# A three-stream software pipeline for the experts of a two-layer network: fewer banks, no empty matmuls, new turn orders

## The chip, the cores and the metric

The kernel runs on one core of one Trainium2 chip. Each engine (TensorE, called PE in the profile; VectorE, DVE; ScalarE, ACT; GpSimd, POOL; SyncE, SP) works through its own queue of instructions strictly in order, and semaphores tie the queues together. The metric is the device time of one launch in microseconds (us), the median over the runs shown; lower is better.

## The reference, cut to what matters

Sixteen images, each 256 tokens of 128 features, pass through two layers with two blocks each. Every block reads a normalised, shifted and scaled copy of the image and adds its gated result back:

```
h = layernorm(x) * (1 + ca) + sa;  x = x + ga * selective_scan(h)          # block a
h = layernorm(x) * (1 + cb) + sb;  x = x + gb * routed_experts(h)          # block b
h = layernorm(x) * (1 + ca) + sa;  x = x + ga * gated_delta_rule(h)        # block c
h = layernorm(x) * (1 + cb) + sb;  x = x + gb * attention_and_experts(h)   # block d
```

Block a is a recurrence over the tokens with 256 channels of 16 states. Block b has eight small experts and a shared one. Block c is a recurrence of 8 heads with keys of 128 and values of 32, computed in two chunks of 128 tokens: a triangular matrix per head and chunk is inverted in five doubling levels, then applied. Block d is one-head attention, then a softmax gate over eight experts of 128 to 512 to 128 features, all of them used:

```
gates = softmax(x @ Wg + bg)
hmid  = relu(einsum('bsh,ehd->bsed', x, W1) + b1)     # "up"
eout  = einsum('bsed,edh->bseh', hmid, W2) + b2       # "down"
x     = x + einsum('bse,bseh->bsh', gates, eout)      # "mix"
```

The images are independent of one another. All arithmetic that matters here is in 32-bit floats.

## The kernel before

The work of an image is a chain of named steps, each with a part on one or several engines. Steps that begin with a_, b_, c_ and d_ belong to the four blocks; the inversion's steps are lev_T (a transpose on DVE), lev_Z (PE product, DVE mask) and lev_TT (PE product, ACT copy into the tile that the next level reads), for five levels and two chunks. The lists SCAN, ROUTED, PROJECT make the first half of an image, PAIRS, INVERT, APPLY, ATTEND, EXPERTS the second.

The kernel overlaps two images. follow() issues, on every engine by itself, the first half of image 0, then a loop of 15 rounds in which the first half of image i and the second half of image i-1 are interleaved, then the second half of image 15. The order inside a round is a hand-written string per engine, TURNS: each letter takes the next step of the first half (x) or of the second (y). No scheduler moves anything: an instruction that waits holds everything behind it on its engine.

The places that the change and the prediction touch, with lines of the profile:

- The scan of block a, eight steps a_scan and a_read. DVE multiplies the spread input (L1382, called drive), runs the recurrence (L1394) and multiplies by the spread output row (L1402). PE spreads the rows over the partitions (L868): a_scan(st) of PE makes the row B that drive st+1 needs, a_read(st) the row C that read st+1 needs, and a_read also sums an earlier step's result (L891). ACT makes the decay factors of a step with four exponentials (L667), and may do so for step st only after recurrence st-2.
- The inversion: PE products at L1024, DVE transposes at L1563 and L1566, DVE masks at L1570, ACT copies at L749. Each chunk has two banks: Z products go to bank 3 or 4, TT products to bank 5 or 6.
- The solve with the inverse, c_R to c_kS: short PE, ACT, DVE hand-overs (L1065, L1073, L1082, L1599, L1606, L1052).
- Block b's chain from the scan's result to its own residual: a_y, a_res, b_norm to b_res.
- c_beta (L1480 is its first instruction) and c_proj (DVE convolutions, L1519), which follow it, and c_scales behind them.
- The experts, d_up (PE L1188, relu on ACT L796), d_down (PE L1198), d_mix (DVE L1695): up products use banks 3 and 4, down products banks 6 and 7, so the relu of one half of an expert runs beside the next up product.
- keep_warm (L1044): 50 matmuls a round on constants whose result nobody reads, put ahead of steps where PE would idle.

The tile inv holds the inversion, then the solve, then attention and the experts' hidden values, one after the other, since one image at a time is in that half.

Of the kernel before, what the change touches and what calls it, by code (L numbers as in the profile page):

```python
# [13 lines left out]
P = 128  # L14
T = 256
# [88 lines left out]
for lv in range(len(LEVELS)):  # L104
    INVERT += [("lev_Z", lv, ch) for ch in range(TILES)] + [("lev_TT", lv, ch) for ch in range(TILES)]
    if lv + 1 < len(LEVELS):
# [6 lines left out]
          ("d_prob",), ("d_turn_p",), ("d_av",), ("d_a",), ("d_xx",), ("d_gates",), ("d_gsub",), ("d_up", 0, 0),  # L113
          ("d_gexp",), ("d_up", 0, 1), ("d_gnorm",), ("d_turn_g",), ("d_yinit",)]
# [9 lines left out]
FIRST_HALF = SCAN + ROUTED + PROJECT  # L124
SECOND_HALF = PAIRS + INVERT + APPLY + ATTEND + EXPERTS

# [38 lines left out]
def build(nc, a, out, NB):  # L165
    with ExitStack() as ctx:
# [83 lines left out]
        x.append(xn[1])  # L250
# [103 lines left out]
        gy_loaded = sig("gates1_loaded", 16)  # L354
# [92 lines left out]

        def follow(eng, turns, steps):


            first = [step for step in FIRST_HALF if step[0] in steps]
            second = [step for step in SECOND_HALF if step[0] in steps]
            for name, *args in first:
                steps[name](0, *args)
            with eng.Fori(1, NB) as i:
                at = {"x": 0, "y": 0}
                for half in turns:
                    name, *args = (first if half == "x" else second)[at[half]]
                    at[half] += 1
                    steps[name](i if half == "x" else i - 1, *args)  # L460
            assert at == {"x": len(first), "y": len(second)}
            for name, *args in second:
                steps[name](NB - 1, *args)
# [3 lines left out]
        def _(sp_):  # L467
# [40 lines left out]
            for i in (NB - 2, NB - 1):  # L508
# [3 lines left out]
                if i == NB - 2:  # L512
                    load_gates(NB - 1, 1, gy_loaded)
# [3 lines left out]
        def _(g):  # L517
# [1235 lines left out]
```

## Time and profile before

| what | us |
|---|---|
| median of 3 runs (lowest, highest) | 2813.87 (2811.92, 2821.78) |
| span of the profiled execution | 2813.2 |
| PE busy, of the span | 2441.0 (87%) |
| DVE busy, of the span | 2212.7 (79%) |
| ACT busy, of the span | 1200.1 (43%) |
| POOL busy, of the span | 549.1 (20%) |
| PE busy in the matmuls without data (L1044) | 272.1 |

The profile is one execution, and its span lies 0.7 us under the median of the timed runs. Busy time counts an engine's own instructions; waiting on a semaphore is not busy. PE's busy time includes the empty matmuls. The same pattern recurs in each of the 15 rounds, so a round is the unit in which this kernel is read.

### The profile page before, as it was taken

The numbers are of one execution on the slowest core, as the hardware profiler recorded it, in microseconds if no ns is written. First come the engines' busy times: TensorE is split into PE (matmuls) and PEld (weight loads), VectorE is DVE, ScalarE is ACT, GpSimd is POOL, SyncE is SP. The second block draws the span as 40 slices with busy tenths as digits, with TensorE's granted clock in tenths as the row PEclk, the third lists the DMA queues.
The fourth block names the chain that finished last, engine by engine and source line by source line (L and its number), as shares of the span: only waits on it lengthen the run. The fifth ranks groups of instructions, "written<-read, shape, count | busy, mean of one in ns | idle before, by whom it ended". The sixth has DMA issues, their size and how long they took to land.

```text
span 2813.2 us, 61085 instructions
## 1 busy us (share of the span) xinstructions
PE 2441.0 (87%) x22584; PEld 1893.0 (67%) x22584; DVE 2212.7 (79%) x5136; ACT 1200.1 (43%) x2697; POOL 549.1 (20%) x497
## 2 busy tenths in 40 slices
PE   3688989888898988989888898988989889898997
PEld 2466768667686766768667586766758667686776
DVE  6677897878879887787878879887887978879742
ACT  3332536344353543436444353543536444253512
POOL 2122221122222022121112222022121112222010
PEclk7789999999999999999999999999999999999998
DMA  4000000000000000000000000000000000000000
GB/s 132 4 2 3 7 4 1 8 3 8 3 7 2 3 8 3 7 3 4 5 3 8 3 7 2 3 8 3 7 3 5 4 3 8 3 7 2 1 6 3
DMA packets 24835, 21.46 MB, mean 8 GB/s; under 512 B 7218, under 2 KB 21571, under 8 KB 24531
## 3 DMA queue, kind: packets, MB, share of 16 engines
q1 hardware_dynamic: 24530, 17.26, 2.2%
q8 instruction: 208, 3.41, 0.5%
q14 instruction: 97, 0.79, 0.1%
HBM read 15.13 MB, written 2.13 MB: 6 GB/s over the span
## 4 chain that ended last, share of the span: by engine, by line
PE 32%; issue 32%; DVE 27%; POOL 4%; ACT 2%; DVEq 0%; POOLq 0%; ACTq 0%
DVE wide L1382 4%; DVE wide L1394 3%; PE banks L891 3%; PE banks L1198 3%; PE banks L1024 3%; PE banks L1188 3%; DVE wide L1402 3%; PE banks L1016 2%; PE banks L1052 2%; DVE inv L1570 2%; PE banks L1005 2%; DVE inv L1566 2%; PE banks L963 1%; PE banks L1065 1%; DVE inv L1557 1%
## 5 line engine op out<-in xcount | busy, mean ns | idle before, releaser
L1519 DVE SCALAR_TENSOR_TENSOR wide<-pad,conv,wide 128x256 f32<-128x256 f32 x864 | 370.0, 496 | 0.0
L561 POOL TENSOR_TENSOR wide<-wide 128x512 f32<-128x512 f32 x128 | 188.3, 1471 | 832.0 <-DVE wide L1402 472.0
L1394 DVE TENSOR_TENSOR_SCAN wide<-wide 128x1024 f32<-128x1024 f32 x128 | 292.9, 2288 | 1.9 <-ACT wide L667 0.3
L667 ACT ACTIVATE wide<-small,a_neg 128x255 f32<-128x255 f32 x512 | 216.0, 496 | 173.9 <-DVE wide L1394 173.0
L1044 PE MATMUL banks<-hideb,identb 128*128 128x512 bf16 x800 | 272.1, 403 | 0.0
L1188 PE MATMUL banks<-inv,up 128*128 128x256 f32 x1024 | 264.5, 387 | 0.0
L1198 PE MATMUL banks<-down,inv 128*128 128x128 f32 x2048 | 256.5, 276 | 0.0
L1198 PEld LDWEIGHTS banks<-down,inv 128*128 128x128 f32 x2048 | 248.7, 192 | 5.0
L796 ACT ACTIVATE inv<-banks,up1b 128x256 f32<-128x256 f32 x512 | 214.0, 480 | 52.0 <-PE banks L1188 51.5
L1024 PEld LDWEIGHTS banks<-inv,mats 64*64 64x64 f32 x5120 | 168.3, 139 | 63.9 <-issue 62.1
L1024 PEld LDWEIGHTS banks<-inv 64*64 64x64 f32 x5120 | 159.5, 135 | 67.4 <-issue 65.3
L1024 PE MATMUL banks<-inv,mats 64*64 64x64 f32 x5120 | 187.5, 226 | 19.6 <-DVE inv L1563 19.5
L1024 PE MATMUL banks<-inv 64*64 64x64 f32 x5120 | 173.1, 220 | 30.8 <-DVE inv L1570 30.2
L749 ACT COPY inv<-banks 128x512 f32<-128x512 f32 x160 | 91.1, 578 | 247.1 <-DVE inv L1566 225.0
L1188 PEld LDWEIGHTS banks<-inv,up 128*128 128x128 f32 x1024 | 181.4, 191 | 17.6
L1382 DVE TENSOR_TENSOR wide<-banks,small 128x1024 f32<-128x1024 f32 x128 | 153.7, 1201 | 11.1 <-PE banks L868 10.8
L868 PE MATMUL banks<-bc,sel3b 96*128 96x256 bf16 x512 | 99.6, 289 | 66.6 <-DVE wide L1402 33.5
L1695 DVE SCALAR_TENSOR_TENSOR inv<-banks,gt,inv 128x128 f32<-128x128 f32 x256 | 77.7, 345 | 100.9 <-PE banks L1198 99.1
L1402 DVE TENSOR_TENSOR wide<-banks,wide 128x1024 f32<-128x1024 f32 x128 | 155.7, 1216 | 1.0
L632 ACT ACTIVATE hT_x<-banks,shift_scale 128x256 f32<-128x256 f32 x48 | 27.1, 564 | 285.6 <-PE banks L832 282.5
L537 POOL TENSOR_TENSOR vscale<-vscale,expo 128x16 f32<-128x16 f32 x16 | 46.3, 2894 | 506.7 <-DVE rq L1528 506.7
L972 PEld LDWEIGHTS banks<-ones_col,wide 128*128 128x128 f32 x1024 | 138.6, 200 | 9.6 <-issue 2.8
(280 smaller groups left out, 4933.4 us busy)
## 6 DMA issues: line engine op xcount, KB each, us to landing
gates_bc<-gate_rows SPq DMA_DIRECT2D x32, 128.0 KB, 2.9
x<-in_x SPq DMA_DIRECT2D x16, 128.0 KB, 2.1
up<-in_W SPq DMA_DIRECT2D x1, 2048.0 KB
out<-xn_y SPq DMA_DIRECT2D x16, 128.0 KB, 2.1
wide<-in_wmod SPq DMA_DIRECT2D x2, 384.0 KB, 5.6
con<-in_con SPq DMA_DIRECT2D x1, 724.0 KB, 4.7
w_k<-in_Wk SPq DMA_DIRECT2D x1, 512.0 KB
w_q<-in_Wq SPq DMA_DIRECT2D x1, 512.0 KB
```

The costliest lines, as they stand in the source:

```text
L561: g.tensor_tensor(ypart[p % 2], r[:, 0:512], r[:, 512:1024], ALU.add).then_inc(a_yp.h, 1)
L667: last = s.activation(decay[st % 2][:, at + 1:at + T], dt[:, c, 1:T], ACT.Exp, scale=a_neg[:, c, st * SG + q:st * SG + q + 1])
L796: s.activation(hm[e % 2][:, m, :], bank(3 + half, T, q * T), ACT.Relu, bias=up1b[:, HB1 * e + m:HB1 * e + m + 1]).then_inc(d_hid.h, 1)
L972: last = t.matmul(bank(2, 1, (kind * TILES + ch) * NH + m), sq[m % 2][:, kind, ch * P:(ch + 1) * P], ones_col[:], start=True, stop=True)
L1024: last = t.matmul(PS[a:b, out, h * HALF:(h + 1) * HALF], weights(h, a, b), values(h, a, b), start=True, stop=True)
L1044: t.matmul(bank(bk), identb[:], hideb[:].unsqueeze(1).broadcast_to([P, HG, P]), start=True, stop=True)
L1188: last = t.matmul(bank(3 + half, T, q * T), up1[:, e, m * P:(m + 1) * P], xxT, start=True, stop=True)
L1198: last = t.matmul(bank(bk, D, j * D), hm[e % 2][:, m, j * P:(j + 1) * P], down1[:, HB1 * e + m, :], start=m == 0, stop=m == HB1 - 1)
L1382: v.tensor_tensor(drive[st % 2].rearrange("p (q c t) -> p q c t", q=SG, c=CB), bank(0).rearrange("p (q t) -> p q t", t=T).unsqueeze(2).bro ...
L1394: v.tensor_tensor_scan(state[st % 2], decay[st % 2], drive[st % 2], 0.0, ALU.mult, ALU.add).then_inc(a_h.h, 1)
L1402: v.tensor_tensor(r, bank(1).rearrange("p (q t) -> p q t", t=T).unsqueeze(2).broadcast_to([P, SG, CB, T]), r, ALU.mult).then_inc(a_rd.h, 1)
L1519: v.scalar_tensor_tensor(dst, src, w, dst, ALU.mult, ALU.add).then_inc(c_conv.h, 1)
```

## The change

Each image's chain is now cut into three parts, a, b and c, at a place of its own on each engine, and a loop round runs part a of image j, part b of image j-1 and part c of image j-2. On DVE part a ends with c_norm2, part b runs from c_beta to c_res, part c from d_norm to the end. Three rounds are written out ahead of the loop, 13 run in it, and two more drain it. So that three images can be under way, hm (the experts' hidden values), gT and x4 get memory of their own, the gate rows are loaded in three pieces, and new waits on the image before guard every shared buffer. The banks are dealt anew: the inversion rotates through banks 3, 4 and 5; the experts have one bank for up (6) and one for down (7). keep_warm and its calls are gone. All four turn strings are new. The diff, cut (of the strings one line each; steps whose bank number alone changes are left out):

```diff
-EXPERTS = [("d_up", 1, 0), ("d_up", 1, 1)]
+EXPERTS = [("d_gates",), ("d_up", 0, 0), ("d_gsub",), ("d_gexp",), ("d_up", 0, 1), ("d_gnorm",), ("d_turn_g",), ("d_yinit",)]
 for e in range(E1):
-    EXPERTS += [("d_down", e, 0), ("d_down", e, 1)]
-    if e + 2 < E1:
-        EXPERTS += [("d_up", e + 2, 0), ("d_up", e + 2, 1)]
+    for half in range(2):
+        if e + 1 < E1:
+            EXPERTS += [("d_up", e + 1, half)]
+        EXPERTS += [("d_down", e, half)]
     EXPERTS += [("d_mix", e)]
...
+CHAIN = SCAN + ROUTED + PROJECT + PAIRS + INVERT + APPLY + ATTEND + EXPERTS
+LAGS = "abc"
+PEEL = len(LAGS)
...
     "gpsimd": (
-        "yyxxyyyyyyxxxxxxxyxyxxyyxyxxx"),
+        "bbbbbbbbbbbccccbcbaabbbbbbbbb"),
...
+        def z_bank(l, ch):
+            return 3 + (4 * l + ch) % 3
+
+        def tt_bank(l, ch):
+            return 3 + (4 * l + 2 + ch) % 3
...
+            def together(j, lags):
+                at = dict.fromkeys(LAGS, 0)
+                for letter in turns:
+                    name, *args = part[letter][at[letter]]
+                    at[letter] += 1
+                    lag = LAGS.index(letter)
+                    if lag in lags:
+                        steps[name](j - lag, *args)
...
+            for j in range(PEEL):
+                together(j, [lag for lag in range(PEEL) if lag <= j])
+            with eng.Fori(PEEL, NB) as j:
+                together(j, range(PEEL))
+            for j in range(NB, NB + PEEL - 1):
+                together(j, [lag for lag in range(PEEL) if j - lag < NB])
...
             def lev_Z(i, l, ch):
-                keep_warm(7, "lev_Z", l, ch)
                 t.wait_ge(c_T.h, c_T.at(i, l * TILES + ch + 1))
+                if l >= 1 and ch == 1:
+                    t.wait_ge(c_TT.h, c_TT.at(i, (l - 1) * TILES + 1))
                 t.sem_inc(released, 1)
-                halves(3 + ch, lambda h, a, b: MTc[ch][a:b, h, a:b], lambda h, a, b: TN[ch][a:b, h, :]).then_inc(c_Z.h, 1)
+                halves(z_bank(l, ch), lambda h, a, b: MTc[ch][a:b, h, a:b], lambda h, a, b: TN[ch][a:b, h, :]).then_inc(c_Z.h, 1)
 
             def lev_TT(i, l, ch):
-                keep_warm(7, "lev_TT", l, ch)
                 t.wait_ge(c_W.h, c_W.at(i, l * TILES + ch + 1))
                 if l >= 1:
-                    t.wait_ge(c_TT.h, c_TT.at(i, (l - 1) * TILES + ch + 1))
+                    t.wait_ge(c_TT.h, c_TT.at(i, l * TILES))
...
             def d_up_(i, e, half):
-                if e == 0:
+                if e == 0 and half == 0:
                     t.wait_ge(d_xx.h, d_xx.at(i, 1))
-                    if half == 1:
-                        t.wait_ge(d_g1.h, d_g1.at(i, 1))
                 else:
-                    t.wait_ge(d_hid.h, d_hid.at(i, HB1 * (e - 1) + 2 * half + 2))
+                    t.wait_ge(d_hid.h, d_hid.at(i, HB1 * e + 2 * half))
                 for q in range(2):
                     m = 2 * half + q
-                    last = t.matmul(bank(3 + half, T, q * T), up1[:, e, m * P:(m + 1) * P], xxT, start=True, stop=True)
+                    last = t.matmul(bank(6, T, q * T), up1[:, e, m * P:(m + 1) * P], xxT, start=True, stop=True)
```

Three places show how the new strings move instructions. The rows name a line, an operation, its tiles and the semaphores that it waits for; line numbers are those of the kernel whose rows they are (ACT's decay exponentials are L667 before and L693 now, its inversion copies L749 and L783; c_T counts DVE's transposes lev_T, a_state its recurrences).

First ACT, in the middle of the inversion. Before, a level's copies stand in the queue as they come free, each ahead of later exponentials:

```order
L749 COPY inv<-banks 128x512 [waits c_T]
L663 REGISTER_ALU
L667 ACTIVATE wide<-small,a_neg 128x255 [waits a_state]
L667 ACTIVATE wide<-small,a_neg 128x255 x3
L746 REGISTER_ALU
L749 COPY inv<-banks 128x512 [waits c_T]
```

Now the two copies of level 2 (lev_TT 2) stand behind the relus of expert 5 and the exponentials of scan steps 6 and 7; here from the second of these relus on:

```order
L830 ACTIVATE hm<-banks,up1b 128x256 [waits d_expert_ps,d_up_ps]
L830 ACTIVATE hm<-banks,up1b 128x256
L689 REGISTER_ALU
L693 ACTIVATE wide<-small,a_neg 128x255 [waits a_state]
L693 ACTIVATE wide<-small,a_neg 128x255 x3
L689 REGISTER_ALU
L693 ACTIVATE wide<-small,a_neg 128x255 [waits a_state]
L693 ACTIVATE wide<-small,a_neg 128x255 x3
L780 REGISTER_ALU
L783 COPY inv<-banks 128x512 [waits c_T]
```

The copies moved behind two more scan steps' exponentials.

Second PE, at the same part of the scan. Before, around the level 2 products and the first scan step, the products wait for their own chunk, and the rows of the scan (L868) follow at once:

```order
L1024 MATMUL banks<-inv 64x64 [waits c_W,c_TT]
L1024 MATMUL banks<-inv 64x64 x15
L1044 MATMUL banks<-hideb,identb 128x512 x2
L1029 REGISTER_ALU
L1024 MATMUL banks<-inv,mats 64x64 [waits c_T]
L1024 MATMUL banks<-inv,mats 64x64 x15
L868 MATMUL banks<-bc,sel3b 128x256 [waits a_read]
L868 MATMUL banks<-bc,sel3b 128x256
L881 REGISTER_ALU
L868 MATMUL banks<-bc,sel3b 128x256 [waits a_drive]
```

Now, from scan step 4 on, lev_Z(3, 1) and lev_TT(3, 0) stand ahead of the rows that scan steps 5 and 6 need (L898), with a scan sum (L921) and an up product (L1193) in between:

```order
L898 MATMUL banks<-bc,sel3b 128x256
L1204 MATMUL banks<-down,hm 128x128 x4
L1049 MATMUL banks<-inv,mats 64x64 [waits c_T,c_TT]
L1049 MATMUL banks<-inv,mats 64x64 x15
L1049 MATMUL banks<-inv 64x64 [waits c_W,c_TT]
L1049 MATMUL banks<-inv 64x64 x15
L898 MATMUL banks<-bc,sel3b 128x256 [waits a_read]
L898 MATMUL banks<-bc,sel3b 128x256
L921 MATMUL banks<-wide,con 128x512 [waits a_y_pair]
L1193 MATMUL banks<-inv,up 128x256 [waits d_hidden]
L1193 MATMUL banks<-inv,up 128x256
```

What was between levels is now between scan rows, and the first product waits for the ACT copies too (c_TT).

Third PE, after the scan. The solve for the second chunk (L1084, L1091, L1099) now stands ahead of the first product of block b that needs the routing weights (L958):

```order
L1084 MATMUL banks<-inv 64x32 [waits c_R,c_TT]
L1084 MATMUL banks<-inv 64x32 x7
L1091 MATMUL banks<-inv,mats 64x32 [waits c_top]
L1091 MATMUL banks<-inv,mats 64x32 x7
L1099 MATMUL banks<-inv 64x32 [waits c_low]
L1099 MATMUL banks<-inv 64x32 x7
L958 MATMUL banks<-con,cf 9x128 [waits b_cf]
L958 MATMUL banks<-con,cf 9x128
```

Before, this solve was over by the end of the scan; it moved into block b's chain.

## Rows read from the trace of the kernel before

**Rows 1.** Page, span and busy time of PE and DVE:

```profile
span 2813.2 us, 61085 instructions
PE 2441.0 (87%) x22584; PEld 1893.0 (67%) x22584; DVE 2212.7 (79%) x5136; ACT 1200.1 (43%) x2697; POOL 549.1 (20%) x497
```

**Rows 2.** Page, groups of instructions: the matmuls without data; xcount, busy us, mean ns:

```profile
L1044 PE MATMUL banks<-hideb,identb 128*128 128x512 bf16 x800 | 272.1, 403 | 0.0
```

**Rows 3.** Instructions of L1480 (c_beta): last numbers are first and last start:

```profile
L1480 DVE COPY bax<-banks x16: 181/184/192, 113.0 to 2635.4; 128x32 f32<-128x32 f32 x16
```

**Rows 4.** Windows of one round; from:to, length, busy us of PE, PEld, DVE, ACT, POOL:

```profile
948.80:986.20 37.40, 37.40 (x250) 34.57 (x249) 34.26 (x93) 30.74 (x72) 1.44 (x1) 1.00 0.00 1
986.20:1016.50 30.30, 25.68 (x138) 19.01 (x136) 21.30 (x63) 9.38 (x21) 13.33 (x13) 1.00 0.05 15
1016.50:1075.80 59.30, 51.67 (x865) 39.66 (x865) 56.69 (x64) 23.88 (x51) 11.14 (x8) 1.00 0.01 2
1075.80:1115.60 39.80, 32.84 (x165) 22.56 (x164) 25.48 (x103) 10.68 (x26) 8.29 (x8) 0.87 0.01 4
```

**Rows 5.** Waits: engine and line, releaser, us in all, times, median:

```profile
DVE stats_x L1263 <- issue: 37.1, 14, 2.8
```

**Rows 6.** Timeline of PE: start, us, line, tiles, shapes, number of instructions:

```profile
951.11 0.38 PE L1175 MATMUL banks<-con,inv 128*128 128x128 f32 x2
...
952.67 0.70 PE L963 MATMUL banks<-hT_x,w_k 128*128 128x256 f32 x2
...
958.88 1.03 PE L1188 MATMUL banks<-inv,up 128*128 128x256 f32 x4
959.74 1.95 PE L1198 MATMUL banks<-down,inv 128*128 128x128 f32 x16
961.52 1.03 PE L1188 MATMUL banks<-inv,up 128*128 128x256 f32 x4
...
1017.39 1.15 PE L1024 MATMUL banks<-inv,mats 64*64 64x64 f32 x32 [1.17 <-DVE inv L1563]
1018.47 0.39 PE L1044 MATMUL banks<-hideb,identb 128*128 128x512 bf16 x1
...
1051.52 0.39 PE L868 MATMUL banks<-bc,sel3b 96*128 96x256 bf16 x2
1051.75 1.02 PE L891 MATMUL banks<-wide,con 128*128 128x512 f32 x2
1052.61 0.38 PE L868 MATMUL banks<-bc,sel3b 96*128 96x256 bf16 x2
...
1054.86 1.08 PE L1082 MATMUL banks<-inv 64*64 64x32 f32 x16 [0.29 <-DVE inv L1599]
```

**Rows 7.** Timeline of ACT: relus of the experts, inversion copy, decay exponentials:

```profile
981.58 0.86 ACT L796 ACTIVATE inv<-banks,up1b 128x256 f32<-128x256 f32 x2
...
1049.62 0.58 ACT L749 COPY inv<-banks 128x512 f32<-128x512 f32 x1 [0.84 <-PE banks L1024]
...
1052.59 1.70 ACT L667 ACTIVATE wide<-small,a_neg 128x255 f32<-128x255 f32 x4 [0.60 <-DVE wide L1394]
```

**Rows 8.** Timeline of DVE in the scan: inversion masks, recurrence, drive, read:

```profile
1047.62 1.27 DVE L1570 TENSOR_TENSOR inv<-banks,con 128x512 f32<-128x512 f32 x2
...
1061.12 2.28 DVE L1394 TENSOR_TENSOR_SCAN wide<-wide 128x1024 f32<-128x1024 f32 x1
1063.32 1.20 DVE L1382 TENSOR_TENSOR wide<-banks,small 128x1024 f32<-128x1024 f32 x1
1064.44 1.21 DVE L1402 TENSOR_TENSOR wide<-banks,wide 128x1024 f32<-128x1024 f32 x1
```

**Rows 9.** Windows: before b_logits, and part of the head; columns as rows 4:

```profile
1082.00:1092.00 10.00, 5.42 (x30) 3.53 (x30) 7.75 (x41) 1.35 (x3) 2.98 (x3) 0.79 0.04 13
56.00:88.00 32.00, 17.45 (x47) 6.65 (x46) 23.40 (x27) 5.22 (x13) 8.17 (x7) 0.66 0.02 5
```

More of the change, by code:

```diff
@@ L446, in build, with after_first @@
         LOADED, LOADED_FIRST, LOADED_LATE = 16 * len(loads), 16 * len(loads_first), 16 * len(loads_late)
-        def follow(eng, turns, steps):
[L451 to L463, printed above, removed]
+        def z_bank(l, ch):
+            return 3 + (4 * l + ch) % 3
+        def tt_bank(l, ch):
+            return 3 + (4 * l + 2 + ch) % 3
+        def after_first(i):
+            return not isinstance(i, int) or i > 0
+        def follow(eng, turns, steps):
+            chain = [step for step in CHAIN if step[0] in steps]
+            a, b = turns.count("a"), turns.count("a") + turns.count("b")
+            part = {"a": chain[:a], "b": chain[a:b], "c": chain[b:]}
+            def together(j, lags):
[6 more added lines that the diff above has]
+                        steps[name](j - lag, *args)
+                assert all(at[letter] == len(part[letter]) for letter in LAGS)
+            for j in range(PEEL):
[4 more added lines that the diff above has]
+                together(j, [lag for lag in range(PEEL) if j - lag < NB])
         @block.sync
@@ L511, in _, with taken, ahead @@
                 sp_.wait_ge(out_stored.h, out_stored.at(i, 16))
-                if i == NB - 2:
-                    load_gates(NB - 1, 1, gy_loaded)
+            def taken(i):
+                sp_.wait_ge(x_new[2].h, x_new[2].at(i, 1))
+                load_gates(i + 1, 2, 3, gy_loaded)
+            def ahead(i):
+                sp_.wait_ge(x_new[0].h, x_new[0].at(i, 1))
+                load_x(i + 1)
+                sp_.wait_ge(x_new[1].h, x_new[1].at(i, 1))
+                load_gates(i + 1, 0, 2, gx_loaded)
+            ahead(0)
+            ahead(1)
+            taken(0)
+            with sp_.Fori(PEEL - 1, NB - 1) as j:
+                put(j - 2)
+                load_gates(j - 1, 3, 4, gz_loaded)
+                ahead(j)
+                taken(j - 1)
+            put(NB - 3)
+            load_gates(NB - 2, 3, 4, gz_loaded)
+            taken(NB - 2)
+            put(NB - 2)
+            load_gates(NB - 1, 3, 4, gz_loaded)
+            put(NB - 1)
         @block.gpsimd
@@ L694, in c_proj @@
                 at = m
-                if m == 0 and isinstance(i, int):
+                if m == 0 and not after_first(i):
                     s.wait_ge(loaded_late, LOADED_LATE)
@@ L787, in d_yinit_ @@
                 s.wait_ge(d_yi.h, d_yi.at(i, 1))
-                s.copy(yacc[:].rearrange("p c d -> p (c d)"), bank(5, T)).then_inc(d_y0.h, 1)
+                s.copy(yacc[:].rearrange("p c d -> p (c d)"), bank(7, T)).then_inc(d_y0.h, 1)
             def d_up_(i, e, half):
@@ L795, in d_up_ @@
                     m = 2 * half + q
-                    s.activation(hm[e % 2][:, m, :], bank(3 + half, T, q * T), ACT.Relu,
+                    s.activation(hm[e % 2][:, m, :], bank(6, T, q * T), ACT.Relu,
                                  bias=up1b[:, HB1 * e + m:HB1 * e + m + 1]).then_inc(d_hid.h, 1)
@@ L1010, in c_prod @@
                 n = 2 * gr + half
+                if n == 0 and after_first(i):
+                    t.wait_ge(d_xx.h, d_xx.at(i - 1, 1))
                 if n >= 2:
-                    keep_warm(7, "c_prod", gr, half)
                     t.wait_ge(c_AT.h, c_AT.at(i, n - 1))
@@ L1502, in c_proj @@
                     n = m - 3
[L1503 to L1505 removed]
+                    if n == 0 and after_first(i):
+                        v.wait_ge(c_O2.h, c_O2.at(i - 1, 1))
                     v.wait_ge(c_th.h, c_th.at(i, n + 1))
```

220 lines of the change are left out of this document (99 added, 121 removed).

## The prediction

> **What bounds the kernel now.** I read the page first. DVE is busy 2212.7 us of 2813.2, PE 2441.0 [rows 1], but 272.1 of PE's time are matmuls that nobody reads [rows 2], so without them PE has 2169, a little less than DVE. Then the starts of one line: c_beta runs once per image, first at 113.0, last at 2635.4 [rows 3], so a round takes (2635.4 - 113.0)/15 = 168.2, with a head of 113.0 and a tail of 2813.2 - 2635.4 = 177.8. DVE's work is 2212.7/16 = 138.3 an image. The other 29.9 of a round are DVE's waits, and the question is what the change makes of them, since DVE does the same work after it.
>
> The windows cut one round at four places that both kernels have [rows 4]: S1 from c_beta to c_scales, S2 to the first lev_T, S3 to the last read of the scan, S4 to the next c_beta. DVE idles 37.4 - 34.3 = 3.1 in S1, 9.0 in S2, 2.6 in S3 and 14.3 in S4. The reader is to see in this that the scan stretch, the longest, is already almost free of waits: what an overlap can win lies in S2 and S4. The chain of waits names one that no order touches: 2.8 at the loop's jump, ahead of L1263, in each of 14 rounds [rows 5].
>
> **The change, part by part.** The added part c takes the experts of an older image, so that they are free to stand anywhere, but each engine still works strictly in order. I went through the new queues of all four engines once, instruction by instruction, over one round, each instruction starting when its engine is free and its semaphores are in, with durations from rows of before. The prices: an up product 959.74 - 958.88 = 0.86 and half a down 1.78/2 = 0.89, an inversion product 18.47 - 17.39 = 1.08, a solve product 1.08, a row B or C 0.23, a scan sum 0.86, 1.56 for the experts' start value [rows 6]; a relu of half an expert 0.86, a copy 0.5 to 0.58, the exponentials of a scan step 1.70 [rows 7]; an inversion mask 1.27/2 = 0.64, a recurrence 2.20, a drive 1.12, a read about the same [rows 8]. A hand-over between engines costs some 0.15 beyond these.
>
> S1: c_beta to c_scales waits 1.5 instead of 3.1.
>
> S2: 8.9 instead of 9.0. Between d_turn_g and the input product that DVE's a_conv needs, PE now has two turns of keys 1.78 (sixteen products of the shape of a down's), the start value 1.56, two ups 1.72, two half downs 1.78 also, the input product 0.87 (as an up), and three short turns of about 1.7 together: 9.4, and ACT's copy 0.58 behind. DVE has 1.8 of other work there. So the wait stays, only its cause is new.
>
> S3: 15.6 instead of 2.6; here the sign is decided. Three waits make most of it, all in the first two order excerpts. (a) Drive 3 is late: from the transposes of level 2 on, the chain goes through ACT's copy 0.5, exponentials 1.70, relu 0.86, exponentials 1.70, copy 0.5, then on PE two TT products 2.16, C 0.23, up 0.86, B 0.23 and two hand-overs 0.3, which is 9.0, while DVE has a read 1.12, a recurrence 2.20 and four short instructions of some 0.6: 5.8. It waits 3.3. (b) Drive 5: PE makes a Z 1.08, half a down 0.89, an up 0.86, C 0.23, a sum 0.86 and B 0.23, with hand-overs 4.45, against a recurrence of 2.20: 2.25. (c) Drive 6: ACT's copy of level 2 stands behind the exponentials of step 7, which may not start before recurrence 5 is done; lev_Z(3, 1) waits for that copy, and the rows C and B that DVE wants next stand behind lev_Z(3, 1). So after recurrence 5: hand-over 0.15, exponentials 1.70, copy 0.5, hand-over 0.15, Z 1.08, TT 1.08, C 0.23, sum 0.86, up 0.86, B 0.23, hand-over 0.15, 7.0 in all, with DVE having nothing else in its queue. Several shorter ones come to 3.0 in the walk. The engine that is late is the same each time: PE's row B, and behind it DVE's recurrence.
>
> S4: 17.8 instead of 14.3. The three products of the second solve (third excerpt), 3 x 1.08, now stand ahead of the coefficients of block b, and nothing on DVE fills that. The jump of 2.8 is in both.
>
> So T' = 138.3 + 1.5 + 8.9 + 15.6 + 17.8 = 182.1 at full clock, against 168.2.
>
> **The matmuls without data** cost nothing on the path as long as they lie in PE's idle time, so taking them away gives nothing back by itself; what they may do is hold the clock. The granted clock falls to 0.79 of 2.4 GHz in the ten us around b_logits, where PE is busy 5.42 even with them, and is 0.66 in a stretch of the head with PE busy 17.45 of 32.0, where part of the time it is at the lower level of 1.2 [rows 9]; in S1 to S3, with PE busy 85 to 100%, it is 1.00 [rows 4]. In the new round PE has 135 of 182 us of work. At the lower level a product takes twice as long. It idles some 8 us ahead of lev_Z(3, 1) in (c), and 4.3 us of PE work follow on the chain; 3.3 follow in S4 and 3 at the start of S1. If all run at the lower level that is +11 a round; if none, 0. I take +5, about the middle, since rows of both kinds exist: T' = 187. The Trainium skill speaks against this part of the change and against the fewer banks: "Perfetto Trace Analysis", section Matmul Optimizations, wants matmuls back to back in batches because power follows use, and all eight PSUM banks in use. The clock of 1.00 beside busy 100% and of 0.66 beside 55% agrees with the first half; by the rule alone I would take the whole 11, T' = 193.
>
> **One bank for up** costs in the tail, where experts run alone: up 0.86, relu 0.86 and hand-overs 0.3 no longer overlap, about 2.1 per half or 4.2 per expert, against PE's 3.5 there, so 8 x 0.7 = 5.6 more. Inside a round other work hides it; (a) holds the exception. Own buffers and the gate loads in three pieces are off the path: the cover is DMA, idle at shares of 0.05 and less [rows 4].
>
> **The sum.** Fifteen intervals as before, since c_beta stands in part b: head 113, less 5 in the first of them, where no part c runs yet, tail 177.8 + 5.6 to 187: 113 + 15 x 187 - 5 + 187 = 3100. The profiled execution of before, on whose 2813.2 this stands, is 0.7 under the median of the timed runs. Break-even is T' = 168, that is waits of 29.9 a round.
>
> **The rivals.** A difference of 0.5% (14 us) is about what a measurement of this kernel can tell from none.
>
> A, fewer waits but slower: the clock costs nothing and one of the walk's waits is hidden by a slack that I charged twice. T' 172 to 182 gives 113 + 15 x T' + 180 = 2870 to 3020. For it: my walk has no mean over rounds, and each round may start with ACT or PE ahead. Against: (c) is a closed chain with nothing to run ahead.
>
> B, low clock through most of a round: with PE idle a quarter of it, the products of all S3 and S4 chains run at half the clock. Twice the 8 us of products in (a) to (c) and S4 and their effects give T' over 193, up to 200: 3190 to 3300. For it the 0.66 of the head, against it the 1.00 elsewhere.
>
> C, the other side, faster: the regimes interleave, ACT's copies come early enough and S2's and S3's waits vanish, so that only S4's 15 and the jump stay: T' = 138.3 + 17.8 = 156, and 113 + 15 x 156 + 180 = 2633. It decides where 14 of the 43.8 waits are hidden. For it: DVE alone would allow 138 and PE 135. Against: the three chains of S3 follow from the queue's order alone, whatever the prices. The Trainium skill stands with this rival: "Perfetto Trace Analysis", section Optimization Strategy, advises interleaving regimes with different most-contended engines, which three images do.
>
> D, about the same: some 12 to 14 hidden, 2800 to 2828.
>
> **How the numbers follow.** Chances: forecast, T' 182 to 193 or 3020 to 3190, 0.47; A 0.23; B 0.15; C 0.11; D 0.04. The likeliest is 3100. The range 2870 to 3250 leaves out C, D and the upper part of B, some 0.2. Slower holds the forecast, A and B, 0.85; same 0.04; faster 0.11.
>
> **What would show it.** In the profile after: c_beta's starts 187 apart; DVE's busy time unchanged at 2213 and its idle time in the recurrence and drive lines, released by PE's row product (L898); a wait of about 7 once a round ahead of one drive, with ACT's exponentials and its copy just before; PE busy near 2170 and its clock under 0.94. I am wrong if drive 6 doesn't wait (then ACT's order is not what decides, and C gains), if the clock stays at 1.00 through S3 (then A), or if S2 and S4 wait less than now.

## The result

The changed kernel takes 3334.48 us (median of 4 runs, 3330.62 to 3336.45), the kernel before 2817.82: a ratio of 1.183, 95% interval 1.181 to 1.186. The direction was forecast; the size was not: 3334 lies above the range, whose top was 3250.

The page of the changed kernel, its span, busy times and the granted clock in 40 slices:

```profile
span 3328.8 us, 59345 instructions
...
PE 2575.9 (77%) x21784; PEld 2125.4 (64%) x21784; DVE 2213.6 (66%) x5136; ACT 1211.9 (36%) x2697; POOL 539.5 (16%) x497
...
PEclk7577888878888888887878888788887888878797
```

DVE does the same work as before (2213.6 us against 2212.7 in [rows 1]) in a span 515.6 us longer. PE has 2575.9 us busy, where the prediction looked for some 2170, although its 272 us of matmuls without data are gone: the same products take longer, at a mean granted clock of 0.823 where it was 0.938. c_beta's line gives the round, as [rows 3] did:

```profile
L1490 DVE COPY bax<-banks x16: 183/183/192, 117.0 to 3121.6; 128x32 f32<-128x32 f32 x16
```

A round is (3121.6 - 117.0)/15 = 200.3 us instead of 168.2, the tail 3328.8 - 3121.6 = 207.2 instead of 177.8, the head 4.0 longer. 482.2 in the fifteen rounds, 29.4 and 4.0 make up the 515.6. The 200.3 is a mean: the first interval, in which no part c runs yet, is 183.5, the others lie between 197.6 and 205.0. One of the shorter ones (198.4), cut at the same four places as [rows 4]:

```profile
1097.64:1140.73 43.09, 34.00 (x144) 29.06 (x145) 35.96 (x104) 25.82 (x59) 3.15 (x5) 0.70 0.01 2
1140.73:1171.68 30.95, 27.12 (x138) 21.04 (x136) 21.76 (x60) 15.48 (x30) 12.74 (x10) 0.98 0.00 1
1171.68:1244.82 73.14, 51.48 (x748) 43.35 (x748) 50.34 (x53) 24.34 (x58) 8.38 (x7) 0.86 0.01 1
1244.82:1296.02 51.20, 41.51 (x333) 34.85 (x332) 29.50 (x110) 9.62 (x22) 9.02 (x9) 0.89 0.04 12
```

DVE idles 7.1, 9.2, 22.8 and 21.7 us in S1 to S4, 60.8 in all; the prediction said 1.5, 8.9, 15.6 and 17.8. PE's clock is 1.00 in none of the four. The waits of its chains (a) and (b), ahead of drives 3 and 5, are 2.16 and 4.07 in this round, where the working had 3.3 and 2.25:

```profile
1200.93 1.23 DVE L1392 TENSOR_TENSOR wide<-banks,small 128x1024 f32<-128x1024 f32 x1 [2.16 <-PE banks L898]
1215.11 1.23 DVE L1392 TENSOR_TENSOR wide<-banks,small 128x1024 f32<-128x1024 f32 x1 [4.07 <-PE banks L898]
```

The wait ahead of drive 6, its chain (c), is there link by link; ACT first, then PE, then DVE, in the timeline of the same round:

```profile
1221.41 1.70 ACT L693 ACTIVATE wide<-small,a_neg 128x255 f32<-128x255 f32 x4 [5.18 <-DVE wide L1404]
1223.02 1.04 ACT L783 COPY inv<-banks 128x512 f32<-128x512 f32 x2
```

```profile
1223.68 1.97 PE L1049 MATMUL banks<-inv,mats 64*64 64x64 f32 x32 [7.71 <-ACT inv L783]
1225.41 1.95 PE L1049 MATMUL banks<-inv 64*64 64x64 f32 x32
```

```profile
1219.09 2.28 DVE L1404 TENSOR_TENSOR_SCAN wide<-wide 128x1024 f32<-128x1024 f32 x1
1229.67 1.22 DVE L1392 TENSOR_TENSOR wide<-banks,small 128x1024 f32<-128x1024 f32 x1 [8.29 <-PE banks L898]
```

Recurrence 5 starts at 1219.09 and ends some 2.2 us later; ACT's exponentials of step 7 were waiting for it (5.18) and start at once, the copies of level 2 follow, lev_Z(3, 1) had waited 7.71 for them, and drive 6 starts at 1229.67 after an idle 8.29. The working said 7.0. The difference is in PE's rows: the two products take 1.97 and 1.95, where the walk at full clock had 1.08 each.

In S1 the reader sees the clock fall behind a wait. PE's timeline, and two windows of it (third to last number: the clock):

```profile
1113.59 1.02 PE L996 MATMUL banks<-ones_col,wide 128*128 128x1 f32 x8 [2.98 <-ACT wide L746]
...
1116.98 1.71 PE L996 MATMUL banks<-ones_col,wide 128*128 128x1 f32 x8
...
1121.96 2.05 PE L1158 MATMUL banks<-inv 128*128 128x256 f32 x4
```

```profile
1107.00:1112.00 5.00, 2.98 (x13) 1.96 (x11) 4.96 (x13) 3.66 (x11) 0.00 (x0) 1.00 0.00 0
...
1117.00:1122.00 5.00, 5.00 (x22) 4.64 (x20) 5.00 (x13) 3.65 (x9) 0.00 (x0) 0.50 0.01 3
```

PE waits 2.98 for ACT. The eight products (L996) right behind that wait take 1.02, the next eight 1.71, and four products of 128x256 take 2.05, where an up product of that shape has 1.03 in [rows 6]; the clock is at the lower level from 1117 to 1122 though PE is busy for all of it. In [rows 4] PE is busy through the whole of S1 at 1.00, with the experts' products between those of c_proj.

DVE's waits over the whole run, for reference below (the numbers are the total, the times and the longest one; the longest is also what the last number of [rows 5] is, and not the median):

```profile
DVE wide L1392 <- PE banks L898: 289.3, 94, 8.3
DVE small L1344 <- ACT pad L663: 152.7, 15, 13.4
DVE inv L1613 <- PE banks L1091: 77.0, 32, 3.4
...
DVE gT L1705 <- PE banks L1176: 46.5, 16, 3.8
...
DVE inv L1620 <- PE banks L1099: 37.3, 28, 2.1
...
DVE mats L1561 <- PE banks L1041: 13.5, 5, 10.0
...
DVE ssq L1538 <- PE banks L996: 1.3, 1, 1.3
```

### The profile page after: what moved, and what is told of

The parts are those of the page before. It is cut to its first block, busy times and chain, and to the rows that moved or that the text cites. A ratio compares the mean times of both kernels' runs of the same rounds, so it can differ in the third digit from the quotient of the medians.

```text
span 3328.8 us, 59345 instructions
## 1 busy us (share of the span) xinstructions
PE 2575.9 (77%) x21784; PEld 2125.4 (64%) x21784; DVE 2213.6 (66%) x5136; ACT 1211.9 (36%) x2697; POOL 539.5 (16%) x497
## 3 DMA queue, kind: packets, MB, share of 16 engines
HBM read 15.13 MB, written 2.13 MB: 5 GB/s over the span
## 4 chain that ended last, share of the span: by engine, by line
PE 53%; DVE 25%; issue 14%; ACT 4%; DVEq 1%; POOL 0%; ACTq 0%; POOLq 0%
PE banks L1049 10%; PE banks L1193 6%; PE banks L1204 5%; PE banks L996 3%; DVE wide L1404 3%; DVE wide L1531 3%; PE banks L921 3%; PE banks L1072 3%; PE banks L987 2%; DVE wide L1392 2%; PE banks L1041 2%; PE banks L1099 2%; DVE inv L1580 2%; PE banks L898 2%; DVE inv L1571 1%
## 5 line engine op out<-in xcount | busy, mean ns | idle before, releaser
L1049 PE MATMUL banks<-inv,mats 64*64 64x64 f32 x5120 | 235.5, 260 | 311.7 <-DVE inv L1580 119.9
L1049 PEld LDWEIGHTS banks<-inv,mats 64*64 64x64 f32 x5120 | 217.5, 171 | 330.9 <-issue 329.0
L830 ACT ACTIVATE hm<-banks,up1b 128x256 f32<-128x256 f32 x512 | 213.2, 467 | 583.4 <-PE banks L1193 583.4
L1531 DVE SCALAR_TENSOR_TENSOR wide<-pad,conv,wide 128x256 f32<-128x256 f32 x864 | 360.7, 486 | 12.0 <-ACT wide L733 11.8
L1193 PE MATMUL banks<-inv,up 128*128 128x256 f32 x1024 | 333.4, 456 | 26.7 <-issue 25.2
L1392 DVE TENSOR_TENSOR wide<-banks,small 128x1024 f32<-128x1024 f32 x128 | 155.9, 1218 | 289.3 <-PE banks L898 289.3
L1204 PE MATMUL banks<-down,hm 128*128 128x128 f32 x2048 | 292.0, 290 | 0.8 <-DVE inv L1714 0.8
L1204 PEld LDWEIGHTS banks<-down,hm 128*128 128x128 f32 x2048 | 280.4, 205 | 18.2 <-issue 5.4
L693 ACT ACTIVATE wide<-small,a_neg 128x255 f32<-128x255 f32 x512 | 217.2, 499 | 128.0 <-DVE wide L1404 107.2
L1193 PEld LDWEIGHTS banks<-inv,up 128*128 128x128 f32 x1024 | 216.2, 230 | 67.7 <-issue 33.1
L996 PEld LDWEIGHTS banks<-ones_col,wide 128*128 128x128 f32 x1024 | 185.8, 264 | 99.9 <-issue 57.2
L996 PE MATMUL banks<-ones_col,wide 128*128 128x1 f32 x1024 | 178.1, 295 | 70.7 <-ACT wide L746 70.7
L783 ACT COPY inv<-banks 128x512 f32<-128x512 f32 x160 | 91.3, 581 | 301.4 <-DVE inv L1580 227.8
L921 PE MATMUL banks<-wide,con 128*128 128x512 f32 x256 | 155.0, 714 | 0.3 <-POOL wide L584 0.3
L898 PE MATMUL banks<-bc,sel3b 96*128 96x256 bf16 x512 | 105.5, 304 | 48.3 <-DVE wide L1412 23.3
L1584 DVE TENSOR_TENSOR inv<-banks,con 128x512 f32<-128x512 f32 x160 | 107.9, 674 | 50.9 <-PE banks L1049 50.9
L733 ACT ACTIVATE wide<-banks,conv 128x256 f32<-128x256 f32 x288 | 121.9, 480 | 20.0 <-DVE kq L1519 10.5
```

What stands on the lines that cost most here:

```text
L693: last = s.activation(decay[st % 2][:, at + 1:at + T], dt[:, c, 1:T], ACT.Exp, scale=a_neg[:, c, st * SG + q:st * SG + q + 1])
L830: s.activation(hm[e % 2][:, m, :], bank(6, T, q * T), ACT.Relu, bias=up1b[:, HB1 * e + m:HB1 * e + m + 1]).then_inc(d_hid.h, 1)
L898: last = t.matmul(bank(bk, T, q * T), sel3b[:, row + q:row + q + 1].broadcast_to([3 * 2 * NS, P]), bc3[:], start=True, stop=True)
L921: t.matmul(bank(2), ident, ypart[st % 2], start=st == 2, stop=st == NG + 1).then_inc(a_yq.h, 1)
L996: last = t.matmul(bank(2, 1, (kind * TILES + ch) * NH + m), sq[m % 2][:, kind, ch * P:(ch + 1) * P], ones_col[:], start=True, stop=True)
L1049: last = t.matmul(PS[a:b, out, h * HALF:(h + 1) * HALF], weights(h, a, b), values(h, a, b), start=True, stop=True)
```

## The experiments

Each run is compared with the kernel before on the same chip (2816 to 2818 us); where it starts from the changed kernel, the number to compare is 3334.

**One edit in ACT's order** (a_act). Steps of ACT, with the strings' other letters as they were:

```diff
 a_scan 6
+lev_TT 2 0
+lev_TT 2 1
 a_scan 7
 a_scan 8
 a_scan 9
-lev_TT 2 0
-lev_TT 2 1
```

> The changed kernel with one edit in ACT's order: the two copies of inversion level 2 stand ahead of the exponentials of scan step 7 instead of behind them. Theory 1 (drive 6 waits 8.1 us a round because of this place in ACT's queue): that wait falls to under 2 us and the round by 5 to 7 us, 3225 to 3260 us. Rival (another chain of the inversion or of the scan takes the time at once): 3305 to 3340 us, with the wait found ahead of a neighbouring drive.

Measured: 3229.0 us, 105 less, 7.0 a round; ratio to before 1.145 (1.142 to 1.147). DVE's wait for the rows of B went from 289.3 to:

```profile
DVE wide L1392 <- PE banks L898: 190.5, 93, 4.0
```

The longest is 4.0 instead of 8.3; in the round looked at, drive 6 waits 1.25 and the 3.98 stands ahead of drive 5. So chain (c) was caused by the place of two copies in one queue. That the gain is the 7.0 of the working is partly luck: the swap leaves 1.25 of the wait, at full clock it takes 5.4 off (below), and the two profiled executions are 5.7 a round apart (200.3 and 194.6).

**Matmuls without data put back** (a_warm, a_warm2). In a_warm:

```diff
+            def keep_warm(bk, n):
+                for _ in range(n):
+                    t.matmul(bank(bk), identb[:], hideb[:].unsqueeze(1).broadcast_to([P, HG, P]), start=True, stop=True)
...
             def lev_Z(i, l, ch):
+                keep_warm(*{(0, 0): (2, 14), (1, 1): (2, 9), (3, 0): (3, 10)}.get((l, ch), (2, 0)))
+                if (l, ch) == (3, 1) and after_first(i):
+                    t.wait_ge(d_hid.h, d_hid.at(i - 1, HB1 * 6))
+                    keep_warm(6, 25)
                 t.wait_ge(c_T.h, c_T.at(i, l * TILES + ch + 1))
```

and likewise 2 to 12 ahead of c_proj 3, 4 and 6 to 10, lev_TT(2, 0), lev_TT(3, 1), the second solve, b_turn, d_turn and d_up(0, 1). a_warm2 adds these, and some ahead of c_turn and of the two solves (cut):

```diff
             def d_scores(i):
+                keep_warm(5, 10)
...
+                    if m == 0:
+                        keep_warm(3, 7)
                     t.wait_ge(c_sq.h, c_sq.at(i, m + 1))
```

> The changed kernel with 512-column matmuls without data put back ahead of the waits of PE (c_proj 3 to 10, the first two levels' Z and TT, lev_Z(3,0), lev_Z(3,1), lev_TT(3,1), the second solve, d_turn, d_up(0,1)), in banks that are free there. Theory 1 (the queues' order gives a round of some 182 us and the lower clock adds the other 18): clock above 0.90, round 184 to 190, 3070 to 3190 us. Rival (the clock is low only because PE waits, and the products that run slowly are not on the path): within 1% of 3334 us, with PE's busy time up and the clock up. Second rival (the added matmuls lie on the path themselves): over 3360 us.

> The changed kernel with the matmuls without data of a_warm and more of them in the stretch where its clock still fell: 10 ahead of d_scores and 7 ahead of the first squares of c_proj (c_beta to c_scales), 4 ahead of c_turn, 2 each ahead of the first solve, 8 instead of 6 ahead of the second. Theory 1 (from c_beta to the first lev_T it is the clock that costs: 75.8 us there against 68 at full clock): clock 0.95 or more, 5 to 8 us less a round than a_warm, 3060 to 3110 us. Rival (these stretches are long by the order alone, or the added matmuls stand on the path): 3165 to 3200 us.

Measured: 3182.6 us (ratio 1.130, 1.127 to 1.133), clock 0.923, a round of 190.6; and 3151.7 us (1.123, 1.116 to 1.130), clock 0.954, a round of 187.9. a_warm lands at the upper end of its theory, a_warm2 between its two, nearer to the rival. The four windows of one round of a_warm2 (S3 is the same 65.2 at 1.00 in a_warm):

```profile
1415.88:1458.21 42.33, 37.00 (x196) 27.34 (x196) 35.84 (x104) 26.58 (x60) 3.17 (x5) 0.92 0.01 3
1458.21:1488.12 29.91, 29.10 (x148) 21.40 (x147) 21.76 (x59) 15.07 (x30) 12.74 (x10) 1.00 0.00 1
1488.12:1553.30 65.18, 56.06 (x805) 42.00 (x805) 50.27 (x53) 24.34 (x58) 8.38 (x7) 1.00 0.01 2
1553.30:1603.58 50.28, 46.61 (x365) 36.22 (x364) 29.51 (x110) 9.62 (x22) 9.02 (x9) 0.97 0.04 12
```

At a clock of 1.00, S3 shortens from 73.1 to 65.2 us with the order unchanged, and DVE idles 14.9 there; S2 idles 8.2. The walk had 15.6 and 8.9. Its three waits in S3, drives 3, 5 and 6 at that clock (L1416 is the drive there):

```profile
1514.26 1.22 DVE L1416 TENSOR_TENSOR wide<-banks,small 128x1024 f32<-128x1024 f32 x1 [2.16 <-PE banks L907]
1526.78 1.23 DVE L1416 TENSOR_TENSOR wide<-banks,small 128x1024 f32<-128x1024 f32 x1 [2.42 <-PE banks L907]
1539.74 1.22 DVE L1416 TENSOR_TENSOR wide<-banks,small 128x1024 f32<-128x1024 f32 x1 [6.69 <-PE banks L907]
```

S1, at 0.92, idles 6.5 and S4, at 0.97, 20.8, where the walk had 1.5 and 17.8: part of this is clock still missing, part the walk's own error, and these runs don't separate the two. Of the 32.1 us by which a round had grown, 12.4 are given back by matmuls whose result nobody reads, on the same order of everything else; so at least that much was clock.

**The kernel before, its own matmuls without data taken away or increased** (b_no_warm, b_warm2):

```diff
-WARM = {
-    ("a_out",): 2, ("b_turn",): 3, ("b_logits",): 2, ("b_coef",): 1, ("c_turn",): 2, ("c_prod", 2, 1): 1,
...
+WARM = {}
```

```diff
-    ("a_out",): 2, ("b_turn",): 3, ("b_logits",): 2,
+    ("a_out",): 4, ("b_turn",): 7, ("a_xproj",): 8, ("c_turn_o",): 9, ("b_logits",): 2,
...
```

> The kernel before without its matmuls without data, nothing else changed. Theory 1 (they hold the clock, and products at the lower level lie on the path): clock from 0.94 to under 0.89, 4 to 10 us more a round, 2880 to 2970 us. Rival (the clock there comes from the experts' products and they are not needed): 2805 to 2830 us.

> The kernel before with more matmuls without data at the places where its clock still falls: a_xproj 8 (none before), c_turn_o 9 (none before), b_turn 7 (3), a_out 4 (2). Theory 1 (PE waits some 2.4 us at each of these places and the products after them run at the lower level, on the path): clock from 0.94 to 0.96 or more, 2 to 4 us less a round, 2755 to 2790 us, faster than both. Rival (the added ones delay the products behind them): 2815 to 2850 us.

Measured: 2882.0 us without (ratio 1.0215, 1.019 to 1.024), the lower end of its theory, clock 0.869, a round of 173.4; 2817.8 us with more (1.0006, 0.999 to 1.002), clock 0.953. S4 of b_no_warm, then of b_warm2:

```profile
1460.02:1501.51 41.49, 31.17 (x143) 22.94 (x142) 25.48 (x102) 10.67 (x26) 8.29 (x8) 0.79 0.01 4
```

```profile
1416.75:1456.51 39.76, 34.24 (x180) 22.49 (x179) 25.48 (x102) 10.70 (x26) 8.30 (x8) 0.96 0.01 4
```

Without them S4 takes 41.5 us at a clock of 0.79 (and S2 and S3 are 1.1 and 1.3 us longer); with more, 39.8 at 0.96, which is what it took at 0.87 in [rows 4]. Why the rise brings nothing can be read in S4, first of the kernel before, then of b_warm2:

```profile
1091.37 2.08 PE L1116 MATMUL banks<-w_o,inv 128*128 128x128 f32 x8 [0.25 <-ACT inv L761]
...
1094.40 0.60 PE L933 MATMUL banks<-con,cf 128*9 128x128 f32 x2 [0.53 <-DVE cf L1449]
```

```profile
1431.84 1.16 PE L1116 MATMUL banks<-w_o,inv 128*128 128x128 f32 x8 [0.46 <-ACT inv L761]
...
1435.35 0.60 PE L933 MATMUL banks<-con,cf 128*9 128x128 f32 x2 [2.13 <-DVE cf L1449]
```

The product of L1116 takes 1.16 instead of 2.08, but the next one that matters, L933, waits for DVE and starts 18.6 us into S4 in both; PE only idles 2.13 ahead of it instead of 0.53. So here the clock costs only where the products that run slowly are waited for: the kernel before loses 64 us without its 50 matmuls a round and wins nothing from 23 more. The rival's number was right for the second of these runs, but not its reason: the clock did rise, and the added matmuls did not delay L933.

**The banks by themselves, in the order of before** (b_one_up, b_three; cut, ACT and DVE read the new banks):

```diff
-                    t.wait_ge(d_hid.h, d_hid.at(i, HB1 * (e - 1) + 2 * half + 2))
+                    t.wait_ge(d_hid.h, d_hid.at(i, HB1 * e + 2 * half))
...
-                    last = t.matmul(bank(3 + half, T, q * T), up1[:, e, m * P:(m + 1) * P], xxT, start=True, stop=True)
+                    last = t.matmul(bank(3, T, q * T), up1[:, e, m * P:(m + 1) * P], xxT, start=True, stop=True)
```

```diff
             def lev_Z(i, l, ch):
+                if l >= 1 and ch == 1:
+                    t.wait_ge(c_TT.h, c_TT.at(i, (l - 1) * TILES + 1))
-                halves(3 + ch, lambda h, a, b: MTc[ch][a:b, h, a:b], lambda h, a, b: TN[ch][a:b, h, :]).then_inc(c_Z.h, 1)
+                halves(3 + (4 * l + ch) % 3, lambda h, a, b: MTc[ch][a:b, h, a:b], lambda h, a, b: TN[ch][a:b, h, :]).then_inc(c_Z.h, 1)
```

> The kernel before with one bank for the up products of both halves, as the changed kernel has it; order and all else as before. Theory 1 (inside a round other work covers the wait for the relu; only the tail pays, 8 x 0.7 us): 2815 to 2830 us. Rival (each half waits in the round too, 0.7 us by 8 experts): 5.6 us a round, about 2900 us.

> The kernel before with the inversion rotating through banks 3, 4 and 5 as in the changed kernel, with the new wait of lev_Z(l,1) on ACT's copy of the level below, and order as before. Theory 1 (where ACT's copies stand ahead in its queue the rotation is nearly free): 2810 to 2850 us. Rival (the copy lies on the path of every level): 3 to 5 us a round, 2865 to 2900 us.

Measured: one up bank 3142.4 us (ratio 1.116, 1.114 to 1.118), far over both expectations; three banks for the inversion 2826.5 us (1.0036, 1.002 to 1.005). S1 of b_one_up, and its largest wait on PE (L1186 is the up product there):

```profile
1411.77:1468.40 56.63, 44.85 (x255) 39.85 (x254) 35.28 (x97) 31.39 (x74) 1.44 (x1) 0.91 0.00 1
```

```profile
PE banks L1186 <- ACT inv L796: 194.4, 128, 2.5
```

S1 grows from 37.4 to 56.6 us: PE idles 11.8 of it, and its products take 7.5 longer at a clock of 0.91. Each of the 128 waits, eight an image, is about 1.5 us, and PE's queue carries c_proj behind it, so that DVE's convolutions wait too (in this stretch DVE is busy 35.3 of 56.6). With its two banks the old order hides the relu. The rotation of the inversion's banks costs next to nothing where ACT's copies come early.

**Two more repairs of the order** (a_s2, a_s4), and all together (a_all, a_warm_act, a_warm2_act). PE's steps in a_s2, where ACT's and DVE's follow, and in a_s4, where DVE's follow:

```diff
-d_turn_g, c_turn_k 0, c_turn_k 1, d_yinit, c_turn_v, d_up 1 0, d_down 0 0, a_turn, c_decay, d_up 1 1, d_down 0 1, a_in
+c_turn_k 0, c_turn_k 1, c_turn_v, d_turn_g, a_turn, c_decay, d_yinit, d_up 1 0, a_in, d_down 0 0, d_up 1 1, d_down 0 1
...
-c_top 1, c_low 1, c_X 1, b_coef, b_up 0
+c_top 1, b_coef, c_low 1, b_up 0, c_X 1
```

> The changed kernel with another order behind c_proj(11): on PE the turns of k and v, then d_turn_g, a_turn, c_decay, d_yinit, one up product, a_in, and the first down products behind a_in; ACT's and DVE's strings follow. Theory 1 (DVE waits 13.4 + 3.5 us here because PE has the experts' products ahead of a_in, at half clock): 5 to 8 us less a round, 3210 to 3260 us. Rival (the products only move to the next stretch, where DVE then waits for PE): 3310 to 3350 us.

> The changed kernel with b_coef and b_up(0) drawn ahead into the second solve on PE and DVE (top, b_coef, low, b_up(0), X). Theory 1 (the solve in front of block b's coefficients costs about 3 us a round): 2 to 3.5 us less a round, 3280 to 3305 us. Rival (the solve waits for itself and moves along with the block): 3320 to 3345 us.

Measured: 3350.6 us (ratio 1.187, 1.182 to 1.192) and 3336.3 us (1.184, 1.179 to 1.189): nothing won. DVE's waits over the run in a_s2, then in a_s4, against those of the changed kernel above:

```profile
DVE small L1344 <- ACT pad L663: 113.2, 15, 9.3
...
DVE mats L1561 <- PE banks L1041: 59.1, 19, 13.1
...
DVE ssq L1538 <- PE banks L996: 31.6, 14, 2.8
DVE gT L1705 <- PE banks L1176: 29.7, 16, 2.0
```

```profile
DVE inv L1613 <- PE banks L1091: 64.5, 32, 3.4
DVE inv L1620 <- PE banks L1099: 58.3, 29, 3.4
```

In a_s2 the waits for a_in (L1344) and for the gates' turn (L1705) fall by 39.5 and 16.8 us, and those for c_prod (L1561) and the squares (L1538) grow by 45.6 and 30.3. In a_s4 the low product's wait (L1613) falls by 12.5 and that of X (L1620) grows by 21.0. Both rivals held (a_s2 at the edge of its range): the time hardly changes. My reading is that PE has as much to do before DVE's next step, only for another step. It isn't the whole account: in a_s4 the wait for a_in (L1344), where nothing was edited, falls from 152.7 to 125.3, and the one ahead of d_mix (L1714) grows from 45.7 to 52.9.

a_all is the changed kernel with a_act, a_s2, a_s4 and a_warm together; a_warm_act is a_warm with a_act, a_warm2_act is a_warm2 with a_act, the last three with 6 instead of 25 matmuls ahead of lev_Z(3, 1).

> The changed kernel with all four repairs: ACT's copies ahead, the orders of a_s2 and a_s4, and the matmuls without data (6 instead of 25 ahead of lev_Z(3,1), where less idle time is left). Theory 1 (order and clock are separate causes, so that their savings add: 10 a round of the matmuls, 7 of the copies, 6 of S2, 2.5 of S4): 2930 to 2990 us. Rival (they are one cause seen twice, since a shorter wait also keeps the clock up): 3030 to 3100 us. Over 2818 us in both, so slower than before.

> a_warm with the edit of a_act in ACT's order, and 6 instead of 25 matmuls without data ahead of lev_Z(3,1). Theory 1 (the edits are independent; what kept a_all from adding up is that its new orders behind c_proj(11) and in the second solve cost time): the 105 us of a_act come off 3183 us nearly whole, 3075 to 3110 us, under a_all's 3146. Rival (order and clock are one cause seen twice): 3130 to 3160 us, like a_all.

> a_warm2 with the edit of a_act. Theory 1: both savings, 2960 to 3020 us, with a round of 176 to 180 us, so still slower than before: at nearly full clock the order alone keeps the round some 8 to 10 us over 168. Rival: 3080 us or more.

Measured: 3146.3 us (ratio 1.117, 1.114 to 1.120), 3117.2 us (1.106, 1.103 to 1.109) and 3060.1 us (1.087, 1.085 to 1.090). a_warm_act is 29 us better than a_all, so the two orders of a_s2 and a_s4 together cost time there. a_all lies above both of its expectations, the other two between theirs: the edit to ACT's queue gave 105 us on its own and gives 65 on top of a_warm, 92 on top of a_warm2. In S3 it gives about the same with and without the added matmuls (65.2 to 59.7 with them; 73.1 to 66.9 without, in one round each). The rest of the difference lies outside S3, where the stretches of low clock fall elsewhere from version to version; why, these runs leave open. The best of them, by stage:

```profile
1379.16:1422.11 42.95, 37.12 (x192) 26.86 (x193) 36.13 (x105) 26.16 (x60) 3.16 (x5) 0.90 0.01 2
1422.11:1453.18 31.07, 30.26 (x152) 22.46 (x150) 21.75 (x59) 15.49 (x30) 12.76 (x10) 0.98 0.00 1
1453.18:1512.92 59.74, 51.97 (x786) 40.15 (x786) 50.27 (x53) 24.37 (x58) 8.39 (x7) 1.00 0.01 2
1512.92:1563.59 50.67, 46.87 (x365) 36.35 (x364) 29.42 (x109) 9.64 (x22) 9.04 (x9) 0.97 0.04 12
```

S3 is 59.7 us, about as long as before the change, at a clock of 1.00, but with less of DVE's work in it (50.3 us; 56.7 in [rows 4]), while S4 has more (29.4; 25.5). So the stretches are to be compared by DVE's idle time: over the kernel before it is longer by 3.7 in S1, 0.3 in S2, 6.9 in S3 and 6.9 in S4. No version of the three streams came near 2818; none of the runs beats the kernel before.

## Why the prediction was right in kind and too small

- **The order's waits: right in their places.** The walk's three waits in S3 are in the profile where it put them, (c) as 8.29 for 7.0. At full clock (a_warm2) they are 2.16, 2.42 and 6.69 for 3.3, 2.25 and 7.0, and the shorter ones 3.6 for 3.0: the sum, 14.9 for 15.6, is better than its parts, since (a) was priced 1.1 too high. S2 has 8.2 there; the terms listed for it (9.4 + 0.58 - 1.8) also come to 8.2, and not to the 8.9 that was carried on. S1's 1.5 was too low: even a_warm2 has 6.5, and most of that is one wait, for the gates' turn (L1705 in the changed kernel: 3.57 in the round shown; 3.82 in a_warm2).
- **The clock: the step that failed.** "If all run at the lower level that is +11 a round; if none, 0. I take +5." The upper bound was no bound. It counted the products of (c), of the second solve and of S1's start. In the profile the lower level reaches well beyond these (0.70 in S1, 0.86 in S3, 0.89 in S4; only S2, at 0.98, is nearly free of it): in the round shown the products of (b) are slow too (an up product of 1.86 us for 1.03 in [rows 6]), and so are c_proj's and one of the scan's sums (1.90 for 1.02); those of (a) are not. S3 alone is 8.0 us longer than at full clock, and a_warm2 shows at least 12.4 a round. Rival B came nearest, with a T' of up to 200 and a chance of 0.15, but not as it was worded: with two levels, a mean of 0.823 means the lower one for some 35% of the time (an estimate), not for most of a round, and its 3300 was passed.
- **Where the 229 us between 3100 and the span went.** The fifteen intervals are 3004.6 instead of 15 x 187 - 5 = 2800, the tail is 20.2 and the head 4.0 longer than forecast. Of the 13.6 that an interval has too much, 7.4 at least are clock beyond the +5. The other 6.2 are the walk's error or more clock: the round shown of a_warm2, at 0.95, has 50.3 of idle time where the walk had 43.8, with the surplus in S1 and S4. So the clock alone does not explain the miss: the tail adds to it, and the walk may.
- **Why the clock fell.** The prediction looked for PE's idle time ahead of lev_Z(3, 1), in the second solve and at the start of S1. It overlooked the rest of S1: [rows 4] shows PE full there, and the reason, that the experts' products stand between those of c_proj, was exactly what the change takes away. S1's PE is busy 34.0 of 43.1 us now. That filling S1 lifts its clock from 0.70 to 0.92 is shown. That the empty matmuls' leaving alone does not lower it is shown too, since b_no_warm, in the old order, keeps S1 at 1.00:

```profile
1330.67:1368.07 37.40, 37.40 (x251) 34.57 (x250) 34.23 (x94) 30.74 (x72) 1.44 (x1) 1.00 0.00 1
```

So the new order or the new banks have a part in it; that the experts' leaving is what did it was argued from the rows, not run.
- **The matmuls without data: half right.** They lie in idle time, but "nothing back by itself" undersold them: 50 a round are worth 64 us before the change, and some 150 a round 183 after it (3334 to 3152, a_warm2).
- **One up bank: the tail's price was right, the cover was the change's own.** Alone, an expert half takes 2.06 us in the tail at full clock, as the working said (2.1), seen in the starts of PE's products:

```profile
3297.49 1.13 PE L1193 MATMUL banks<-inv,up 128*128 128x256 f32 x4
...
3299.55 1.13 PE L1193 MATMUL banks<-inv,up 128*128 128x256 f32 x4
```

Inside the round the new order does cover it: PE's waits for the relu ahead of an up product come to this over the run, where b_one_up has 194.4.

```profile
PE banks L1193 <- ACT hm L830: 0.9, 1, 0.9
```

In the old order the one bank cost 325 us (b_one_up).
- **The tail: too small.** 207.2 for 187, where the prediction's own terms (177.8 + 5.6) give 183.4. From c_beta to the last image's first up product are 161.3 us instead of 141.4, from there to the end 45.9 instead of 36.4. So the experts cost 9.5 more, not 5.6; their first three up products ran at the lower level (2.05 to 2.08 us each). The other 19.9 I put to the drained round, in which the experts of image 14 still stand between the steps of image 15, at a clock of 0.68 to 0.96. That is read from the trace, and no run took it apart. The prediction took that round to be nearly as free as the old tail.
- **Faster by interleaving (rival C): not here.** The Trainium skill ("Perfetto Trace Analysis", section Optimization Strategy) suggests interleaving regimes with different most-contended engines. This interleaving made the kernel slower by a factor of 1.183: S1 of the kernel before was such a stretch already, with c_proj on DVE and the experts on PE; the change took them apart. The Trainium skill ("Perfetto Trace Analysis", section Matmul Optimizations) wants matmuls back to back in batches. The runs agree: with matmuls put into the gaps the clock went from 0.823 to 0.954 and the time from 3334 to 3152, and the T' of 193 that was worked out with that rule was nearer to the 200.3 than the 187 that was taken, if still too low.

## What to carry to other kernels

With in-order queues, walk the new order through with old durations: here it gave the place of the three main waits and, at full clock, their sizes to within some 1.1 us. Then ask which engine was kept busy by the work that moves away: here the clock fell from 1.00 to 0.70 in the stretch where TensorE had run full, and products became slower far from the chain that was found. An order and its buffers belong together: one bank less cost 325 us in the old order and, of direct waits, next to nothing in one made for it. And a wait that is shortened by a swap can return at the next instruction, as in two of the three swaps here, so look at the sum of the waits.

## What the hardware showed unexpectedly

- PE was busy for every microsecond and still at the lower level: 5.00 of 5.00 us at 0.50 from 1117 to 1122, while c_proj ran. The busy share of the profile did not tell the level here.
- In S4 of two versions of the kernel before the clock was 0.87 and 0.96, and S4 took 39.8 us in both: the products that became faster were not the ones waited for.
